# Nine matrix frames beside seven row frames in a graph kernel's build loop, with the first and the last block taken out of it

## Chip, cores, metric

The kernel runs on one core of a Trainium2 chip. The metric is the device time of one execution in microseconds. Three executions of the kernel before are given with their median, and one more was profiled.

## What is computed

The input is a graph of N = 3125 nodes with 64 features each and E = 103125 directed edges, sorted by their target `dst`. Each edge has a source `src`, a type out of 16 and a weight. Four layers follow each other, each with a residual and a layer norm:

```python
x = _layernorm(x + _L0_gnn_ref(x, L0_gnn_weight, src, dst, edge_type_16), axis=-1)
x = _layernorm(x + _L1_gnn_ref(x, edge_index, 3125, L1_gnn_W, L1_gnn_b), axis=-1)
x = _layernorm(x + _L2_gnn_ref(x, edge_index, edge_weight), axis=-1)
x = _layernorm(x + _L3_gnn_ref(x, edge_index, edge_weight, L3_gnn_fc_w, L3_gnn_bias, L3_gnn_prelu_a), axis=-1)
```

Layer 0 adds for each edge `x[src] @ weight[type]` into row `dst`. Layer 1 takes the mean of x over the incoming edges, then two linear maps. Layer 2 adds `weight * x[src]` into `dst`. Layer 3 applies the same weighted sum four times, takes absolute differences of the results, and ends in a linear map, a bias and a PReLU.

## The kernel before

**Idea.** The kernel builds the graph's matrices as dense fp32 matrices in DRAM, `weights_t` (summed edge weights) and `counts_t` (edge counts), 25 chunks of 125 nodes each way, and then multiplies by them: one product with the counts (layer 1), five with the weights (layers 2 and 3). Layer 0 needs no matrix: `rel_rows` in DRAM holds x @ weight[r] for all nodes and types, GpSimd gathers from it the row of each edge with indirect DMAs, 128 edges in each (a tile; there are 806), and TensorE adds the rows up by target with a selection matrix.

**Setup.** SP and ScalarE load x and the edges. TensorE computes the rows of `rel_rows` (`y_unit`, L1322), ScalarE and VectorE copy them (L699, L872), SP stores them (L517). TensorE turns the edge arrays (L1340), VectorE makes tables from them: places in the stage (`tab_frame`), the frames after which a block is complete (`tab_end`), first chunks of the row blocks (`tab_c0`). `tables_ready` is given; then VectorE checks that the edges spread evenly enough for the fixed windows (L950 to L973), writes `tab_flag` and gives `flag_ready`. With the reference's edges the flag is 0, and the general path behind `If(flag > 0)` is not taken.

**The loop.** 12 iterations (`LOOPS`) of 16 matrix frames (2 * `SF`) and 14 row frames (2 * `KF`). A matrix frame takes four tiles of edges: VectorE makes one-hot matrices of the sources (L1017) and of the keys (L1020), ScalarE multiplies the keys by the edge weights (L742) and casts the source matrix (L746), TensorE multiplies them into two banks (`frame_sums`, L1424, 12 passes), VectorE adds the frame's first node into the stage (L997, L998), and ScalarE copies the others into the stage in SBUF (`put_out`, L735, L736), once per frame. The stage is a ring of two blocks of 125 nodes. When a block is complete, SP stores both its matrices with ten DMAs (L528) and waits for them (L540); then the block's half is free (`blk_free`), for which VectorE waits in `first_node`. A row frame takes four gathered tiles: VectorE makes the selection (L1033), TensorE adds the rows into a bank (`frame_rows`, L1435, 16 passes). Seven row frames are a block of rows; there are 29 (`NB`). At the end of one, VectorE takes out its sum (`block_out`, L1004 to L1007), TensorE shifts it to its chunk (L1408), and VectorE adds it to `acc` (`block_add`, L1013). `gathered` holds two blocks of rows, and GpSimd waits for `rel_done` of the block two earlier, row frame by row frame:

```python
for b in range(MID):
    gather(b)

pool.wait_ge(flag_ready, 1)
...
for b in range(MID, NB):
    gather(b)
```

A tail of ten more matrix frames with seven row frames (`AHEAD`) follows the loop. It brings 202 matrix frames and the row blocks 0 to 24 to their end (`MID` = 25).

**The late stage.** Chunks 0 to 19 of `acc` are then final. VectorE normalises them (`norm(0, ...)`), TensorE turns them (`x1_turned`, L1498), ScalarE copies them (L793, behind `stage_free`, which SP gives after the last store), and TensorE runs 36 slices of the count product (`slice_sums`, L1517), spread between the 27 row frames of blocks 25 to 28, while SP loads slices of `counts_t` into a ring of five (L557, L559). After the last gather comes `norm(1, ...)` of chunks 20 to 24 (its last step is L1166), which gives `x_ready`. Then nine late count slices follow, the mean, the norm of layer 1 (its step L1235 frees product 1), and the products.

**The products.** A product has 45 slices (`SEQ`, L1593), of 9 column groups by 5. Three groups, 15 slices, stay resident in SBUF over all five products; the other 30 pass through the ring. SP's order after `x_ready` is fixed: `keep(0)` (five resident slices), two ring loads, `keep(1)`, three ring loads, after `own_put` `keep(2)`, then the other ring loads, each behind the use of its place. `by_nodes` (L1545) comes at slice 33 and at the end.

## Time and profile before

| | us |
|---|---|
| median of three executions | 1544.34 |
| lowest and highest of them | 1542.35, 1546.32 |
| the profiled execution, its own time | 1544.52 |
| its span in the profile | 1542.8 |
| busy: TensorE, VectorE, ScalarE, GpSimd | 1159.4, 794.0, 781.4, 778.7 |
| mean granted clock of TensorE | 0.923 of full speed |

A span is shorter than the execution's time by what lies around it, 1.7 us here. The busy times are means over very different stages, and say little by themselves; the views of the stages say more. PE is TensorE, DVE is VectorE, ACT is ScalarE, POOL is GpSimd, and SPq is SP's queue of DMA issues.

### The profile page before, as it was taken

What the parts mean: (1) busy time and instruction counts of PE and PEld (TensorE: products, weight loads), DVE (VectorE), ACT (ScalarE), POOL (GpSimd) and SP (SyncE); (2) the same over time, 40 slices, a digit from 0 to 9 for tenths busy, and PEclk for the clock granted to TensorE, in tenths of its full rate; (3) what the DMA queues carried; (4) which work ended last, traced back from release to release, by engine and by line L of the source; (5) the groups of instructions that cost most, each with busy time, mean ns of one, the idle gap of its engine ahead of it and who ended that gap; (6) DMA issues with size and microseconds to landing.
All of it is one profiled execution on the core that took longest, in us unless ns stands there. A gap on an engine that the chain in (4) does not pass through costs nothing.

```text
span 1542.8 us, 30196 instructions
## 1 busy us (share of the span) xinstructions
PE 1159.4 (75%) x9706; PEld 804.2 (52%) x9707; DVE 794.0 (51%) x2019; ACT 781.4 (51%) x1594; POOL 778.7 (50%) x842
## 2 busy tenths in 40 slices
PE   6576676766676776777666675597759999999994
PEld 3355555555555655555555554344425555555544
DVE  3686867777686768777776877221500200000215
ACT  4497868788787879778787886000000100000011
POOL 3377777777777777777777777775000000000000
PEclk9699989899998989999898998799779999999998
DMA  9438879787787979797777789999899889898971
GB/s 284 150 54 124 124 101 132 112 123 110 110 124 108 129 114 134 110 132 109 112 109 110 110 129 137 275 396 375 327 420 363 334 341 359 315 386 297 398 259 30
DMA packets 235673, 307.25 MB, mean 199 GB/s; under 512 B 189213, under 2 KB 192561, under 8 KB 235553
## 3 DMA queue, kind: packets, MB, share of 16 engines
q1 hardware_dynamic: 206473, 278.38, 70.3%
q0 software_dynamic: 26176, 26.63, 10.5%
q10 hardware_dynamic: 2904, 0.94, 0.4%
q8 instruction: 40, 0.66, 0.2%
q14 instruction: 80, 0.66, 0.2%
HBM read 211.95 MB, written 93.91 MB: 198 GB/s over the span
## 4 chain that ended last, share of the span: by engine, by line
PE 31%; POOL 31%; DMA 16%; issue 12%; DVE 4%; SPq 4%; ACT 2%; ACTq 1%; DVEq 0%; POOLq 0%
POOL body L647 31%; PE ps L1593 21%; DMA body<-rel_rows,body 6%; DMA body<-weights_t 3%; PE ps L1424 3%; DMA body<-counts_t 3%; PE ps L1517 3%; SPq L528 2%; DMA counts_t<-body 2%; PE ps L1322 1%; PE ps L1435 1%; ACT body L742 1%; PE ps L1545 1%; SPq L563 1%; DMA counts_t_last<-body 1%
## 5 line engine op out<-in xcount | busy, mean ns | idle before, releaser
L647 POOL DMA_INDIRECT body<-rel_rows,body x806 | 766.4, 951 | 246.0 <-issue 240.5
L1424 PE MATMUL ps<-body 128*128 128x175 f32 (+5 forms) x2418 | 493.6, 359 | 186.1 <-ACT body L742 175.7
L1424 PEld LDWEIGHTS ps<-body 128*128 128x128 f32 (+1 forms) x2418 | 382.0, 174 | 267.0 <-issue 212.5
L742 ACT ACTIVATE body<-body 128x175 f32<-128x175 bf16 (+3 forms) x808 | 327.5, 477 | 106.0 <-DVE body L1020 71.9
L1593 PE MATMUL ps<-body 128*64 128x375 f32 (+1 forms) x2250 | 356.5, 462 | 24.1 <-DMA body<-weights_t 22.3
L1593 PEld LDWEIGHTS ps<-body 128*64 128x64 f32 x2250 | 190.5, 136 | 181.7 <-issue 109.3
L1020 DVE TENSOR_SCALAR body<-body 128x175 bf16<-128x175 f32 (+3 forms) x808 | 243.6, 363 | 0.7 <-issue 0.6
L735 ACT COPY body<-ps 128x950 f32 x203 | 197.7, 974 | 78.8 <-DVE body L998 77.6
L1435 PE MATMUL ps<-body 128*64 128x65 f32 x3224 | 150.5, 234 | 93.2 <-DMA body<-rel_rows,body 88.3
L1435 PEld LDWEIGHTS ps<-body 128*64 128x64 f32 x3224 | 124.9, 144 | 138.8 <-issue 112.0
L773 ACT COPY y_t<-ps 128x375 f32<-128x375 f32 (+1 forms) x45 | 20.2, 450 | 314.5 <-PE ps L1593 314.5
L997 DVE TENSOR_TENSOR body<-body,ps 128x50 f32 x203 | 50.4, 248 | 222.7 <-PE ps L1424 214.0
L1017 DVE TENSOR_TENSOR body<-ps,body 128x512 f32<-128x512 f32 x202 | 137.3, 680 | 0.3 <-DVE ps L984 0.3
L998 DVE COPY body<-ps 128x475 f32 x203 | 132.2, 651 | 0.0
L1033 DVE TENSOR_TENSOR body<-ps,body 128x512 f32<-128x512 f32 x175 | 119.2, 681 | 7.8 <-issue 7.6
L746 ACT CAST body<-body 128x512 bf16<-128x512 f32 x202 | 121.8, 603 | 0.0
L1266 DVE COPY body<-ps 128x1024 f32<-128x1024 f32 (+1 forms) x6 | 5.9, 990 | 211.0 <-PE ps L1545 211.0
L736 ACT COPY body<-ps 128x475 f32 x203 | 114.0, 561 | 0.0
L1517 PE MATMUL ps<-body 128*64 128x375 f32 (+1 forms) x450 | 86.4, 466 | 5.4 <-DMA body<-counts_t 3.9
L1028 DVE TENSOR_SCALAR body<-body 128x128 f32<-128x128 f32 x106 | 23.5, 297 | 68.1 <-PE ps L1435 67.1
L1517 PEld LDWEIGHTS ps<-body 128*64 128x64 f32 x450 | 35.8, 136 | 42.1 <-issue 24.7
L802 ACT COPY y_t<-ps 128x375 f32<-128x375 f32 (+1 forms) x9 | 4.0, 449 | 84.9 <-PE ps L1517 84.9
(191 smaller groups left out, 409.7 us busy)
## 6 DMA issues: line engine op xcount, KB each, us to landing
body<-weights_t SPq DMA_DIRECT2D x140, 937.5 KB, 9.4
weights_t<-body SPq DMA_DIRECT2D x120, 312.5 KB
counts_t<-body SPq DMA_DIRECT2D x120, 312.5 KB
body<-counts_t SPq DMA_DIRECT2D x40, 937.5 KB, 10.7
body<-rel_rows,body POOLq DMA_INDIRECT x806
rel_rows<-body SPq DMA_DIRECT2D x12, 1024.0 KB, 5.9
body<-weights_t_last SPq DMA_DIRECT2D x25, 312.5 KB, 3.2
weights_t_last<-body SPq DMA_DIRECT2D x5, 312.5 KB
```

The source lines that it names most:

```text
L647: pool.indirect_dma_start(out=gathered[:, b % 2, G * k + s, 0:F], out_offset=None, in_=y_dram[:, :], in_offset=bass.IndirectOffsetOnAxis(a ...
L735: act.copy(stage[:, :, :, bass.ds(q + 1, FW - 1)], frame)
L742: last = act.activation(key_w[:, b, KO[s]:KO[s] + KW[s]], key_b[:, b, KO[s]:KO[s] + KW[s]], ACT.Copy, scale=e_stage[:, half, s0 + s, 2:3])
L746: act.copy(sel_b[:, b, :, :], sel_f[:, b, :, :]).then_inc(sel_ready, 1)
L998: v.tensor_copy(stage[:, 1, :, bass.ds(q2 + 1, FW - 1)], ps[:, 2 * b + 1, 0:FC].rearrange("p (d c) -> p c d", c=CH)[:, :, 1:FW]).then_inc( ...
L1017: v.tensor_tensor(sel_f[:, b, :, :], numbers(G), e_stage[:, half, s0:s0 + G, 0:1].to_broadcast([P, G, P]), ALU.is_equal).then_inc(self_rea ...
L1020: last = v.tensor_scalar(key_b[:, b, KO[s]:KO[s] + KW[s]], iota_f[:, CH * SUB[s][0]:CH * SUB[s][1]], e_stage[:, half, s0 + s, 1:2], None, ...
L1033: v.tensor_tensor(dsel[:, b, :, :], numbers(G), d_stage[:, half, G * k:G * k + G].unsqueeze(2).to_broadcast([P, G, P]), ALU.is_equal).then ...
L1424: last = pe.matmul(ps[:, 2 * b + m, CH * SUB[s][0]:CH * SUB[s][1]], sel[:, b, s, :], key[:, b, KO[s]:KO[s] + KW[s]], start=(s == 0), stop= ...
L1435: last = pe.matmul(ps[p:p + P // 2, 6 + half, 0:D1], dsel[:, b, s, p:p + P // 2], gathered[:, half, G * k + s, :], start=(k == 0 and s == ...
L1517: last = pe.matmul(o, x1[:, c, :], m[:, :, ci, :], start=(c < ends[0] + 2), stop=(c >= ends[1] - 2))
L1593: last = pe.matmul(o, x[:, c, :], m[:, :, ci, :], start=(c < 2), stop=(c >= CH - 2))
```

## The change

Five things are done, all in one step.

- **Loop.** `SF` goes from 8 to 9, `LOOPS` from 12 to 11: 11 iterations of 18 matrix frames and 14 row frames. Four matrix frames are left for the tail, with seven row frames (`AHEAD` = 1, 2, 2, 2). The loop handles the row blocks 1 to 22, the tail block 23 (`MID` = 24); blocks 24 to 28, 34 row frames, are left for the late stage.
- **First block.** Row block 0 isn't gathered from `rel_rows`. At the start GpSimd gathers its 28 tiles of rows of x itself, before its small weight loads. After the tables VectorE makes for each tile a selection by target and type (up to 20 nodes by 16 types, 320 columns), TensorE adds the rows into four banks, ScalarE and VectorE copy these sums, and 64 passes over the 16 relation weights give the block's sum. Only then does the loop start. The gathers from `rel_rows` start with block 1.
- **Check of the tables.** In VectorE's order it stands now behind the loop, in front of the tail, with two more bounds for block 0. `flag_ready` comes there.
- **Last block.** Block 24 of the matrices isn't stored and loaded: ScalarE copies its weights and VectorE its counts to `last_w` and `last_c`; the count sums of the last group read `last_c`, its weights are stored to DRAM later, after the first five count loads. The last group comes first among the early count slices. `stage_free` is gone.
- **Resident slices.** They get places of their own (`PLACES`). Seven of the 15 are loaded among the count slices (after count loads 5, 8, ... 23). After `x_ready` come four, then five ring loads, two more, six ring loads, and the last two.

```diff
-SF = 8
+SF = 9
-LOOPS = 12
+LOOPS = 11
-ROWS = 2 * KF * LOOPS
-AHEAD = [0, 1, 1, 0, 1, 1, 0, 1, 1, 1]
-MID = NB - 4
+ROWS = 2 * KF * LOOPS + KF
+AHEAD = [1, 2, 2, 2]
+MID = NB - 5
+ZS, ZB, ZW = 4, 11, 20
+Z_NODES = [(max(ZS * t - ZB, 0), ZS * t - ZB + ZW) for t in range(NT)]
+PLACES = [0, 1, 2, 9, 10, 13, 14, 7, 8, 3, 4, 5, 6, 11, 12]
+EARLY = 7
...
+        KEEP_AT = [5 + 3 * j for j in range(EARLY)]
+        EARLY_GROUPS = [GROUPS - 1] + list(range(GROUPS - 1))
+        COUNTS = [slice_ for slice_ in FIRST_ORDER if slice_[0] != GROUPS - 1]
...
+            sp.dma_start(z_src[:, :], src_in[0:NT * P].rearrange("(t p) -> t p", p=P)).then_inc(z_src_loaded, 16)
...
-            for i in range(CH):
+            for i in range(CH - 1):
...
-            sp.sem_inc(stage_free, 1)
+            sp.wait_ge(last_made, 2)
...
+            for n, (g, cg) in enumerate(COUNTS):
+                if n >= CG:
+                    sp.wait_ge(slice_used, CG + n)
+                sp.dma_start(ring[:, n % CG, :], counts_t[0][g, cg]).then_inc(landed[n % CG], 16)
+                if n == CG - 1:
+                    for a in range(CG):
+                        sp.dma_start(weights_t[1][a].rearrange("p (c s) -> p c s", s=BLK), last_w[:, CI * a:CI * a + CI, :]).then_inc(last_stored, 16)
+                if n in KEEP_AT:
+                    j = KEEP_AT.index(n)
+                    if PLACES[j] in (9, 10):
+                        sp.wait_ge(last_stored, 16 * CG)
+                    keep(j)
...
             sp.wait_ge(x_ready, 1)
-            keep(0)
-            load(1, 0)
-            load(1, 1)
-            keep(1)
-            for n in range(2, CG):
-                load(1, n)
+            for j in range(EARLY, 11):
+                keep(j)
+            for n in range(CG):
+                load(1, n, True)
             sp.wait_ge(own_put, 2)
-            keep(2)
+            for j in range(11, 13):
+                keep(j)
             for n in range(CG, len(STREAM)):
                 load(1, n)
+                if n == 2 * CG:
+                    for j in range(13, RES * CG):
+                        keep(j)
...
+            pool.wait_ge(z_idx_made, 1)
+            for t in range(NT):
+                pool.indirect_dma_start(out=z_rows[:, t, 0:F], out_offset=None, in_=x_in[:, :],
+                                        in_offset=bass.IndirectOffsetOnAxis(ap=z_idx[:, t:t + 1], axis=0)).then_inc(rows_landed[0][t // G], 16)
...
-            for b in range(MID):
+            for b in range(1, MID):
                 gather(b)
...
+            act.wait_ge(z_used, NT)
+            act.copy(z_sums[0:D1, 0:2 * ZN, :].rearrange(FLAT), ps[0:D1, 0:2, :].rearrange(FLAT)).then_inc(z_copied, 1)
...
+            act.copy(last_w[:, :, :], stage[:, 0, :, FW:FW + BLK]).then_inc(last_made, 1)
...
+            for t, (a, b) in enumerate(Z_NODES):
+                if t >= 2:
+                    v.wait_ge(z_used, t - 1)
+                v.tensor_scalar(z_sel[:, t % 2, 0:RELS * (b - a)], iota_f[:, 0:RELS * (b - a)], float(RELS * a), z_key[:, t:t + 1], ALU.add, ALU.is_equal).then_inc(z_sel_ready, 1)
+            v.wait_ge(z_used, NT)
+            v.tensor_copy(z_sums[0:D1, 2 * ZN:Z_END, :].rearrange(FLAT), ps[0:D1, 2:4, :].rearrange(FLAT)[:, 0:RELS * (Z_END - 2 * ZN)]).then_inc(z_copied, 1)
+            v.wait_ge(z_through, 1)
...
+            with v.Fori(0, LOOPS) as it:
+                for j in range(2 * SF):
...
             tiles_min, tiles_max = dmin[0:1, 0:NF * G], dmax[0:1, 0:NF * G]
...
             v.sem_inc(flag_ready, 1)
...
-            with v.Fori(0, LOOPS) as it:
-                for j in range(2 * SF):
...
+            v.tensor_copy(last_c[:, :, :], stage[:, 1, :, FW:FW + BLK]).then_inc(last_made, 1)
...
+            for t, (a, b) in enumerate(Z_NODES):
+                pe.wait_ge(z_sel_ready, t + 1)
+                if t % G == 0:
+                    pe.wait_ge(rows_landed[0][t // G], 16 * G)
+                for bank in range(a // ZN, -(-b // ZN)):
+                    c, d = max(a, ZN * bank), min(b, ZN * bank + ZN)
+                    last = pe.matmul(ps[0:D1, bank, RELS * (c - ZN * bank):RELS * (d - ZN * bank)], z_rows[:, t, :],
+                                     z_sel[:, t % 2, RELS * (c - a):RELS * (d - a)], start=bank not in banks, stop=(t == NT - 1), skip_group_check=True)
+                    banks.add(bank)
+                last.then_inc(z_used, 1)
+            pe.wait_ge(z_copied, 2)
+            pe.wait_ge(z_one_step, 3)
+            for r in range(RELS):
+                for p in (0, P // 2):
+                    last = pe.matmul(ps[p:p + P // 2, 6, 0:D1], z_sums[0:D1, p:p + P // 2, r], rel_one[0:D1, r, :], start=(r == 0), stop=(r == RELS - 1))
+            last.then_inc(z_through, 1)
```

## Rows read from the trace of the kernel before

**Rows 1.** The page's DMA share in 40 slices; windows: busy us (count) per engine, clock, DMA, GB/s.
```profile
DMA  9438879787787979797777789999899889898971
...
300.00:400.00 100.00, 70.16 (x645) 56.72 (x644) 78.32 (x204) 84.93 (x176) 75.62 (x81) 0.98 0.86 123
1120.00:1140.00 20.00, 11.30 (x55) 4.49 (x52) 0.00 (x0) 0.47 (x1) 0.00 (x0) 0.74 1.02 422
```

**Rows 2.** Line L647, GpSimd's gathers: ns min/median/max, first and last start us, idle before.
```profile
L647 POOL DMA_INDIRECT body<-rel_rows,body x806: 941/947/1574, 58.5 to 1069.4; - x162
...
  issue: 240.5, 788
```

**Rows 3.** Line L735, ScalarE's eviction, once per frame, in five stretches.
```profile
L735 ACT COPY body<-ps x9: 964/972/981, 92.4 to 122.5; 128x950 f32 x9
...
L735 ACT COPY body<-ps x3: 964/977/981, 99.7 to 106.5; 128x950 f32 x3
...
L735 ACT COPY body<-ps x13: 965/977/983, 143.7 to 191.4; 128x950 f32 x13
...
L735 ACT COPY body<-ps x3: 962/972/979, 204.6 to 216.5; 128x950 f32 x3
...
L735 ACT COPY body<-ps x3: 964/973/981, 485.0 to 496.3; 128x950 f32 x3
```

**Rows 4.** Waits over the whole span: us in total, times, longest.
```profile
PE ps L1435 <- DMA body<-rel_rows,body: 88.3, 50, 5.3
...
ACT body L742 <- issue: 32.1, 12, 4.7
```

**Rows 5.** Timeline at a turn of the loop: start us, us, engine, line.
```profile
488.94 1.62 ACT L742 ACTIVATE body<-body 128x175 f32<-128x175 bf16 x4 [2.52 <-issue]
...
490.70 7.03 PE L1424 MATMUL ps<-body 128*128 128x175 f32 x24 [3.16 <-ACT body L742]
```

**Rows 6.** Timeline of the setup: VectorE's tables and check, GpSimd's idle time, the loop's start.
```profile
52.32 0.40 DVE L922 TENSOR_SCALAR body<-body 128x202 f32<-128x202 f32 x1
...
57.69 0.20 POOL L640 MEMSET body<- 128x56 f32 x1 [44.40 <-DMA rel_rows<-body]
...
58.11 1.89 DVE L950 TENSOR_TENSOR body<-body 1x808 f32<-1x808 f32 x2
...
65.01 0.14 DVE L973 TENSOR_SCALAR tab_flag<-body 1x1 int32<-1x1 f32 x1
...
66.89 0.69 DVE L1017 TENSOR_TENSOR body<-ps,body 128x512 f32<-128x512 f32 x1 [0.34 <-DVE ps L984]
```

**Rows 7.** The page's DMA queues: packets, MB, share of 16 engines.
```profile
q0 software_dynamic: 26176, 26.63, 10.5%
```

**Rows 8.** Timeline: two row frames of TensorE inside the loop.
```profile
404.55 1.13 PE L1435 MATMUL ps<-body 128*64 128x65 f32 x16 [4.34 <-DMA body<-rel_rows,body]
...
408.83 0.69 PE L1435 MATMUL ps<-body 128*64 128x65 f32 x16
```

**Rows 9.** Lines L528 and L540, SP's store of a block and its end (last start us).
```profile
L528 SPq DMA_DIRECT2D weights_t<-body x5: 359/659/1188, 887.5 to 890.2; - x5
...
L540 SPq EVENT_SEMAPHORE  x2: 17/17/17, 880.1 to 912.4; - x2
```

**Rows 10.** Timeline: VectorE's last step before x_ready, and before product 1.
```profile
1083.06 0.49 DVE L1166 TENSOR_TENSOR body<-body,ln_r 128x320 f32<-128x320 f32 x1
...
1110.69 1.23 DVE L1235 TENSOR_TENSOR body<-body,ln_r 128x1024 f32<-128x1024 f32 x1
```

**Rows 11.** The chain that ended last, in product 1: start us, us, what.
```profile
1122.61 25.31 DMA body<-weights_t
...
1148.05 42.60 PE ps L1593 x249
...
1191.16 1.86 PE ps L1545 x61
```

**Rows 12.** DMA queues from 480 to 492 us, around a turn of the loop.
```profile
q14 instruction: 4, 0.03, 0.9%
```

More of the change, by code:

```diff
@@ L183, in build @@
         xt = body.take([P, PAIRS, P])
+        z_src = body.take([NT, P], I32)
+        z_src_f = body.take([NT, P])
+        z_key_f = body.take([NT, P])
         assert body.at <= stage_end
+        body.restart()
+        z_sums = body.take([P, P, RELS])
+        assert body.at <= 3 * TG * P * 4
+        body.at = 3 * TG * P * 4
+        rel_one = body.take([P, RELS, D1])
+        assert body.at <= 5 * TG * P * 4
         body.at = stage_end
         y_rows = body.take([P, YB, 2, RELS * F])
+        e_gid = body.take([P, TP], I32)
+        dsel = body.take([P, 2, G, P])
+        d_stage = body.take([P, 2, NT])
+        iota_f = body.take([P, 512])
+        iota_p = body.take([P, 1])
+        blk_row = body.take([P, NB + 1])
+        blk_sum = body.take([P, D1])
+        blk_turn = body.take([P, 2, P])
+        tab_c0 = body.take([1, NB + 1], I32)
+        late_dst = body.take([P, NT * (NB - MID)])
+        live_end = body.at
         e_all = body.take([P, TP, 4])
@@ L214, in build @@
         t_v = body.take([1, 2, NF * G])
-        t_w = body.take([1, 3 * G])
-        t_l = body.take([1, 3 * G])
+        t_w = body.take([1, 3 * G + 2])
+        t_l = body.take([1, 3 * G + 2])
+        t_z = body.take([1, 2 * NT])
         t_x = body.take([1, 2])
@@ L220, in build @@
         tab_frame = body.take([1, NF + 1], I32)
-        tab_c0 = body.take([1, NB + 1], I32)
         tab_lo = body.take([1, CH], I32)
@@ L422, in roots_in @@
             return 2 * (n - 1) + i + 1
[L424 removed]
+        EARLY_GROUPS = [GROUPS - 1] + list(range(GROUPS - 1))
+        FIRST_ORDER = [(g, cg) for g in EARLY_GROUPS for cg in range(CG - 1)] + [(g, CG - 1) for g in range(GROUPS)]
+        COUNTS = [slice_ for slice_ in FIRST_ORDER if slice_[0] != GROUPS - 1]
+        assert all(FIRST_ORDER.index(slice_) == n + CG - 1 for n, slice_ in enumerate(COUNTS)) and len(COUNTS) % CG == 0
         STORE = 2 * CG * 16
@@ L545, in _ @@
                 sp.sem_inc(x_stored, 1)
-                for i in range(CH):
+                for i in range(CH - 1):
                     sp.wait_ge(x_built, i + 1)
@@ L1349, in bounds @@
                 last.then_inc(bound_put, 1)
-            for u in range(8):
+            for u in range(2):
+                y_unit(u)
+            pe.wait_ge(z_idx_made, 1)
+            for u in range(2, 8):
                 y_unit(u)
@@ L1508, in slice_sums @@
                 g, cg = FIRST_ORDER[n]
[L1509 to L1513 removed]
+                late = n >= (CG - 1) * GROUPS
+                bank = (g if late else EARLY_GROUPS.index(g)) % 2
+                ends = (FIRST_C, CH) if late else (0, FIRST_C)
+                if g < GROUPS - 1:
+                    s = n - (CG - 1)
+                    pe.wait_ge(landed[s % CG], 16 * (s // CG) + 16)
+                    m = ring[:, s % CG, :].rearrange("p (b c d) -> p b c d", b=GB, d=BLK)
+                else:
+                    pe.wait_ge(last_made, 2)
                 for ci in range(CI):
                     c = cg * CI + ci
[L1516 to L1517 removed]
+                    half = slice(F * (c % 2), F * (c % 2) + F)
+                    if g < GROUPS - 1:
+                        last = pe.matmul(ps[half, bank, 0:GN].rearrange("p (b d) -> p b d", d=BLK), x1[:, c, :], m[:, :, ci, :],
+                                         start=(c < ends[0] + 2), stop=(c >= ends[1] - 2))
+                    else:
+                        last = pe.matmul(ps[half, bank, 0:BLK], x1[:, c, :], last_c[:, c, :], start=(c < ends[0] + 2), stop=(c >= ends[1] - 2))
                 last.then_inc(slice_used, 1)
```

273 lines of the change are left out of this document (160 added, 113 removed).

## Prediction

> **What bounds the kernel now.** I read the profile in the order in which time passes. First the stretches: the span has a setup up to about 67 us, a loop over the graph's edges up to about 950 us, a stage of late gathers and count sums up to x_ready at 1083.6 us, and five matrix products up to the end [rows 1]. In the loop no engine is full: from 300 to 400 us ScalarE is busy for 85 us, VectorE for 78, TensorE for 70. So the bound is a queue or a chain.
>
> The second view is GpSimd's gathers. They begin at 58.45 us and run to 1069.4 us, 806 of them, and the idle time ahead of one is nearly always "issue" (240.5 us in 788 of 806 places [rows 2]), so GpSimd was hardly ever held: (1069.37 - 58.45) / 805 = 1.256 us per gather, so 35.2 us for a block of rows of 28 gathers, and that is the clock of loop and late stage alike. The loop handles eight matrix frames beside one block of rows, so it is paced at 35.2 / 8 = 4.40 us per matrix frame.
>
> The third question is how fast matrix frames go when they don't wait for a gather, since the change asks nine of them per block. ScalarE's eviction L735 runs once per frame. In a stretch without waits nine of them start between 92.4 and 122.5 us, eight periods: 3.76 us per frame, with seven row frames among them; beside the one frame that has no row frame two periods take 6.8 us; a stretch with small waits gives 47.7 / 12 = 3.98 [rows 3]. At the turn of the loop two periods take 216.5 - 204.6 = 11.9 us and 496.3 - 485.0 = 11.3 us [rows 3]. ScalarE sits there for 2.5 us with "issue" (32.1 us in 12 places, one for each turn [rows 4]), and after it 24 matmuls take 7.03 us [rows 5], where 24 in the clean stretch fit into 7.5 us beside all else: TensorE stood for 3.2 us ahead of them and starts cool. The rest of what the loop takes is a wait of TensorE for gathers that have not landed: 88.3 us in 50 places [rows 4].
>
> **The change, part by part.**
>
> *Block 0 in front of the loop.* Removed: 28 gathers behind rel_rows, 35.2 us of GpSimd's queue. Added: 28 gathers from x, in GpSimd's empty time (it idles for 44.4 us up to 57.7 [rows 6]). At 1.256 us they run from about 7 to 42 us; the twelve small weight loads go behind them, and land about when TensorE asks for them (a delay of 0 to 1 us). The gathers also load the DMA engines, in the slice where these are nearly full (9 tenths, then 4 [rows 1]). Software gathers take 10.5% of 16 engines over the span [rows 7], so 28 of them 0.105 x 1543 x 28 / 806 = 5.6 us. Bounds for the setup: 0 (absorbed in the second slice) and 6. I take 2.
>
> Then a serial phase is put in front of the loop. 28 selections of up to 320 columns: VectorE's nearest row is 0.40 us for 202 columns [rows 6]; I take 0.48. With two buffers a pair of steps is one selection, one matmul pair on TensorE and two handoffs. TensorE will be cool: 16 row matmuls took 1.13 us cool and 0.69 warm [rows 8]. That gives 0.6 us a step (bounds 0.42 and 0.8), 16.8 us. Two copies side by side 1.0 us, 64 passes of row-sized matmuls 2.8 warm to 4.5 cool, I take 3.8, handoffs 0.8: together 22.4 us (16 to 29). Against this VectorE's check of the tables (L950 to L973, 58.1 to 65.2 us, 7.1 us [rows 6]) leaves the front. VectorE's first L1017 moves from 66.9 to 66.9 - 7.1 + 22.4 + 2 + 0.2 = 84.4 us.
>
> *The loop.* Its iteration now has 18 matrix and 14 row frames. GpSimd's pace would be 2 x 35.2 = 70.3 us. The frames' own pace: 30.1 us for eight frames with seven row frames, plus one more frame without a row frame, 3.4 us, 33.5 us per half; the turn adds 11.6 - 6.8 = 4.8 us. That makes 67.0 + 4.8 = 71.8 us (bounds 70.3, the gathers' pace, and 76.4, with every frame at 3.98). So the frames become the bound, by a little. 11 iterations take 790 us, and VectorE leaves the loop about 2 us sooner than that: 84.4 + 788 = 872. Stores of finished blocks stay hidden: one takes 912.4 - 887.5 = 24.9 us [rows 9], and by the reference's edges seven or eight frames lie between the frame that frees a block and the one that needs it, 26 us or more. If that cover goes, it costs 1 to 2 us per block.
>
> *Where the time of GpSimd goes now.* The table check is moved past the loop, and with it `flag_ready`. GpSimd waits for it between gather(MID - 1) and gather(MID). Its blocks 1 to 23 are through at 60.5 + 23 x 35.2 = 870 us at the earliest; the flag comes at 872 + 7.1 + 0.8 (two new bounds) + 1 (leaving the loop) = 881. Behind that wait stand all 134 late gathers, and behind VectorE's check the four frames of the tail. So x_ready = 881 + 0.5 + 133 x 1.256 + (1083.6 - 1069.4) = 1062.7 us, 20.9 us earlier than before [rows 10]. A gain of 35.2 was possible; about 12 us are lost to the flag, 2 to the setup. The late stage has 34 row frames of 0.7 us and 36 count slices of 43 / 25 = 1.7 us, 85 us of TensorE, and 39 loads of 2.3 us, 90 us of DMA. Both begin some 25 us after the flag (tail, first norm, copies), and end before the last gather lands, 167 us after it.
>
> *Last block on chip.* The last block's store, 25 us like the others [rows 9], stands now between the loop and the first count sum. It is replaced by two copies of some 3.3 us (3125 elements; 0.97 us for 950 [rows 3]). Nothing of this counts, since GpSimd's gathers run through it both before and after; it only brings the count sums forward.
>
> *Seven resident slices early.* TensorE could start product 1 at 1110.7 + 1.2 = 1111.9 us [rows 10], but the chain waits on weights_t until 1147.9 us [rows 11]. Then it runs through to by_nodes at 1191.2, the last 25 of 33 slices in 43 us. All 33 would take 43 x 33 / 25 = 57 us, and by_nodes would come at 1169: 22 us were lost. The load that ended the wait was the 21st after x_ready, the first of the second ring round (15 resident ones stand ahead of it). After the change nine loads less stand ahead of it (seven early, two moved behind n = 10). At 937.5 KB and 422 GB/s [rows 1] one takes 2.27 us: 20.5 us less. The two moved ones can cost 1 us later. I take 19.5 (bounds 15 and 24). The seven loads themselves lie in the late stage, where DMA has some 50 us free (167 - 25 - 90).
>
> **Sum.** -20.9 - 19.5 = -40.4 us. The profiled execution took 1544.52 us around a span of 1542.8; its median of three runs is 1544.34, the same for this purpose. 1544.5 - 40.4 = 1504.1, so 1504 us.
>
> **Rivals.**
> 1. *The gathers stay the bound.* If the frames manage 70.3 us or less per iteration and the setup is short, the flag comes before block 23 is gathered, and x_ready moves by 35.2 less 2: -33 - 19.5 gives 1492 us. For it: with gathers landed far ahead some waits vanish even from the clean stretch. Against it: the flag needs the whole loop plus 9 us, and is later than 870 even at 70.3 us per iteration (865 then) once the setup phase takes 5 us more than I count.
> 2. *Slower: the matrix frame's own pace is the 4.40 us of now.* Then an iteration takes 18 x 4.40 = 79.2 us, the flag comes at 962, and the time is 1504 + 11 x 7.4 = 1585 us. It decides from 75.5 us per iteration on, where (75.5 - 71.8) x 11 eats the gain. For it: the frames of the stretch at 3.98, and that ScalarE is at 85% already. Against it: the clean stretch at 3.76 [rows 3], and the 88.3 us of waits for landings [rows 4], about the size of what (4.40 - 3.76) x 192 = 123 us less 12 turns of 4.8 asks for.
> 3. *The turn of the loop gets dearer.* The rows show four instruction packets at a turn [rows 12], and ScalarE idle for 2.5 us there. If the longer body needs two packets more at each turn, and these come at half the price or the whole of it, 1 or 2 us each, it adds 22 to 44 us: 1526 to 1548.
> The Trainium skill (Runtime: NRT & Kernel Launch, "Instruction fetch mechanics") says that a taken branch whose target is outside the current window forces a fetch before execution goes on; by that rule each of the 11 turns pays, and a longer body pays more if it reaches over one more fetch. The trace agrees in the place of the packets; the price above is from the rows alone.
> 4. *The resident slices don't pay* (product 1 waits for the next load in line): 1518 to 1524 us.
>
> **How the numbers follow.** Forecast (the flag late, 1492 to 1517): 0.55. Rival 1: 0.13. Rival 4: 0.1. Rival 3: 0.12. Rival 2 in full or in part: 0.1. The range: downwards rival 1 with product 1 at its better bound (1492 - 5 = 1487); upwards the forecast with setup +7, product 1 +5 and the loop at 73.6 us per iteration, midway to its upper bound (+20), which is 1536 and takes in rival 4 and half of rival 3. Rival 2, the loop's upper bound and the rest of rival 3 lie outside. A measurement of this kernel can tell about 0.3%, 4.6 us, from no change. Faster 0.84, same 0.05, slower 0.11.
>
> **What would show it.** In the profile of the changed kernel: the first L1017's counterpart at 78 to 91 us; evictions 3.7 to 3.8 us apart and 71.8 us per iteration; nearly no wait of row matmuls for rel_rows in the loop; one idle gap of GpSimd of about 10 us before gather(24), ended by VectorE; last gather at about 1048 us; the wait for weights_t in product 1 down from 25 us to under 6. The prediction is wrong if GpSimd shows no such gap, if gaps come inside the loop (GpSimd held by rel_done), or if an iteration takes over 74 us.

## The result and the profile after

The changed kernel takes **1598.07 us** (median of 4 runs, 1594.94 to 1598.85) against 1544.41 for the kernel before in the same comparison: a ratio of 1.0345, 95% interval 1.0331 to 1.0358. It was forecast at 1504 us, 94 us less. The profiled execution has a span of 1595.9 us.

Read in the order of the prediction, the setup comes first. The timeline shows 28 selections and 64 passes, and then VectorE's first step of the loop (before: the last row of [rows 6]):

```profile
63.02 0.39 DVE L1052 TENSOR_SCALAR body<-body 128x320 f32<-128x320 f32 x1 [0.53 <-PE ps L1536]
...
80.47 3.99 PE L1544 MATMUL ps<-body 65*64 65x65 f32 x64 [1.13 <-DVE body L1054]
...
86.10 0.69 DVE L1098 TENSOR_TENSOR body<-ps,body 128x512 f32<-128x512 f32 x1 [0.34 <-DVE ps L1065]
```

The loop begins at 86.1 us, 84.4 was forecast. Its pace is in ScalarE's eviction, once per matrix frame (instructions, ns min/median/max, first and last start; it answers to [rows 3]):

```profile
L820 ACT COPY body<-ps x199: 962/972/987, 90.5 to 976.5; 128x950 f32 x199
```

198 periods are 11 iterations of 18 frames: (976.5 - 90.5) / 11 = **80.5 us** each, where 71.8 was forecast. The frames between did not get slower: behind the first one of an iteration (5.3 us) they are mostly 3.3 to 4.6 us apart, 3.86 on average (4.19 before, with its waits for gathers), and eight periods from 99.9 us on take 129.3 - 99.9 = 29.4 us, where [rows 3] have 30.1. The time is at the turn. This is the timeline of the second turn, ScalarE, VectorE and SyncE:

```profile
236.22 3.93 SPq L591 DMA_DIRECT2D weights_t<-body  x5
...
240.20 10.95 SPq L591 DMA_DIRECT2D counts_t<-body  x5
...
241.98 0.98 ACT L820 COPY body<-ps 128x950 f32 x1
242.85 0.57 ACT L821 COPY body<-ps 128x475 f32 x1
...
250.02 0.69 DVE L1098 TENSOR_TENSOR body<-ps,body 128x512 f32<-128x512 f32 x1 [8.37 <-issue]
...
258.92 1.62 ACT L827 ACTIVATE body<-body 128x175 f32<-128x175 bf16 x4 [15.49 <-issue]
...
260.69 1.67 PE L1576 MATMUL ps<-body 128*128 128x175 f32 x4 [16.77 <-ACT body L827]
```

ScalarE ends its frame at 243.4 and waits for nothing that the profile shows, for 15.5 us; VectorE does so for 8.4 us; TensorE waits for ScalarE. While they stand, the ten DMAs of a block's store, issued from 236.2 us on, are moving. Of instruction packets, the view of DMA queues shows two between 246 and 249 us, none from 249 to 255, two between 255 and 257: VectorE goes on after the first two, ScalarE after the second two. (The trace doesn't say to which engine a packet belongs.) The trace's packet times show the same at all ten turns: ScalarE goes on 1.5 to 3.3 us after the end of an instruction packet, whether it stood for 4.7 or for 15.5 us, and no instruction packet of the loop takes longer than 1.4 us itself. So the time is lost before these packets move. The row for 246 to 249 us:

```profile
q14 instruction: 2, 0.02, 3.0%
```

The waits over the span say it in sums (before, [rows 4], ScalarE's line had 32.1 us in 12 places, 4.7 at most):

```profile
POOL body L726 <- issue: 261.7, 753, 32.3
...
ACT body L827 <- issue: 97.5, 9, 15.5
POOL body L726 <- PE ps L1587: 85.6, 25, 14.7
...
DVE body L1098 <- issue: 45.8, 7, 9.1
```

The table is worked out from the evictions' start times. A turn is the period between the last eviction of one iteration and the first of the next; beside it stands when the last block's store ahead of it, or over it, began.

| turn of the changed kernel | 1 | 2 | 3 | 4 | 5 | 6 | 7 | 8 | 9 | 10 |
|---|---|---|---|---|---|---|---|---|---|---|
| period, us | 17.2 | 19.0 | 15.1 | 8.3 | 9.7 | 18.0 | 14.8 | 8.2 | 10.7 | 17.5 |
| store began before the last eviction by, us | 2.3 | 5.8 | 14.8 | 23.2 | 28.7 | 5.8 | 13.6 | 23.8 | 27.6 | 1.9 |

A store takes some 25 us [rows 9]. Where it began less than 15 us before the turn and so lies over it, the turn takes 14.8 to 19.0 us; where it is nearly or wholly through, 8.2 to 10.7 (at the turns of 9.7 and 10.7 the next store began 1.9 and 1.6 us after the last eviction). In the kernel before, the eleven turns take 5.8 to 8.1 us, and their stores began 22.8 to 27.7 us ahead of each. Even there the store shows: at the seven turns where its end (L540) came 0.3 to 2.0 us before the last eviction they take 5.8 to 6.6 us, at the four where it came 1.1 to 2.8 us after it 7.2 to 8.1. The distance is no chance: a block ends every 202 / 25 = 8.1 frames, and 16 frames are nearly two blocks, so store and turn keep their distance. With 18 frames they drift against each other.

Behind the loop, GpSimd's long gap is a single row, as forecast, but later and longer (32.3 us; 11 forecast), since VectorE gives the flag only once the loop has ended. Inside the loop GpSimd was held too, by row frames that came late: 71.5 us of the 85.6 above fall between 85 and 900 us.

```profile
974.26 0.99 POOL L726 DMA_INDIRECT body<-rel_rows,body  x1 [32.27 <-issue]
```

From this gather on the forecast's steps hold. It said 1062.7 - 881 = 181.7 us from flag to x_ready; it took 182.7 (974.3 to 1157.0). In product 1 the chain that ended last shows 12.5 us of weights_t where 25.3 stood [rows 11] (under 6 forecast):

```profile
1205.71 12.48 DMA body<-weights_t
1218.23 25.68 PE ps L1754 x159
1244.43 1.86 PE ps L1706 x61
```

by_nodes comes 1244.4 - 1157.0 = 87.5 us after x_ready. Before it was 1191.2 - 1083.6 = 107.6 us, so product 1 gained 20.1 us (19.5 forecast): the wait is 12.8 us shorter, and 159 matmuls stand behind it instead of 249, so it also comes later in the product.

### The profile page after: what moved, and what is told of

Read it like the earlier page. It is cut to its first block, busy times and chain, and to the rows that moved or that the text cites. A ratio compares the mean times of both kernels' runs of the same rounds, so it can differ in the third digit from the quotient of the medians.

```text
span 1595.9 us, 30291 instructions
## 1 busy us (share of the span) xinstructions
PE 1158.1 (73%) x9741; PEld 801.5 (50%) x9742; DVE 810.9 (51%) x2073; ACT 783.5 (49%) x1593; POOL 779.7 (49%) x843
## 2 busy tenths in 40 slices
DMA packets 229203, 304.47 MB, mean 191 GB/s; under 512 B 182667, under 2 KB 186043, under 8 KB 229035
## 4 chain that ended last, share of the span: by engine, by line
PE 39%; issue 18%; DVE 12%; ACT 9%; POOL 8%; DMA 6%; DVEq 4%; ACTq 2%; SPq 2%; POOLq 0%
PE ps L1754 20%; PE ps L1576 13%; POOL body L726 8%; ACT body L827 7%; DVE body L1101 5%; DMA body<-weights_t 3%; DVEq L545 2%; DMA counts_t<-body 2%; SPq L591 2%; PE ps L1675 1%; PE ps L1536 1%; PE ps L1448 1%; DVE body L1078 1%; ACTq L545 1%; DVE body L1114 1%
## 5 line engine op out<-in xcount | busy, mean ns | idle before, releaser
L726 POOL DMA_INDIRECT body<-rel_rows,body x778 | 738.9, 950 | 347.3 <-issue 261.7
L1576 PE MATMUL ps<-body 128*128 128x175 f32 (+5 forms) x2418 | 476.5, 350 | 321.2 <-ACT body L827 299.3
L1576 PEld LDWEIGHTS ps<-body 128*128 128x128 f32 (+1 forms) x2418 | 371.1, 169 | 402.1 <-issue 352.7
L1754 PE MATMUL ps<-body 128*64 128x375 f32 (+1 forms) x2250 | 351.6, 459 | 8.8 <-DMA body<-weights_t 6.2
L1754 PEld LDWEIGHTS ps<-body 128*64 128x64 f32 x2250 | 189.4, 135 | 162.6 <-issue 92.0
L1587 PE MATMUL ps<-body 128*64 128x65 f32 x3112 | 140.2, 233 | 44.7 <-DMA body<-rel_rows,body 34.7
L1098 DVE TENSOR_TENSOR body<-ps,body 128x512 f32<-128x512 f32 x202 | 137.6, 681 | 55.1 <-issue 45.8
L1587 PEld LDWEIGHTS ps<-body 128*64 128x64 f32 x3112 | 114.5, 142 | 90.0 <-issue 80.1
L1114 DVE TENSOR_TENSOR body<-ps,body 128x512 f32<-128x512 f32 x161 | 109.7, 682 | 5.3 <-issue 5.3
L1675 PE MATMUL ps<-body 128*64 128x375 f32 x400 | 92.4, 555 | 0.2 <-issue 0.2
L1109 DVE TENSOR_SCALAR body<-body 128x128 f32<-128x128 f32 x134 | 29.6, 301 | 84.4 <-PE ps L1587 80.7
L1675 PEld LDWEIGHTS ps<-body 128*64 128x64 f32 x400 | 41.3, 158 | 32.3 <-issue 23.7
## 6 DMA issues: line engine op xcount, KB each, us to landing
weights_t<-body SPq DMA_DIRECT2D x120, 312.5 KB
counts_t<-body SPq DMA_DIRECT2D x120, 312.5 KB
body<-weights_t_last SPq DMA_DIRECT2D x25, 312.5 KB, 2.7
weights_t_last<-body SPq DMA_DIRECT2D x5, 312.5 KB
```

What stands on the lines that cost most here:

```text
L726: pool.indirect_dma_start(out=gathered[:, b % 2, G * k + s, 0:F], out_offset=None, in_=y_dram[:, :], in_offset=bass.IndirectOffsetOnAxis(a ...
L1098: v.tensor_tensor(sel_f[:, b, :, :], numbers(G), e_stage[:, half, s0:s0 + G, 0:1].to_broadcast([P, G, P]), ALU.is_equal).then_inc(self_rea ...
L1114: v.tensor_tensor(dsel[:, b, :, :], numbers(G), d_stage[:, half, G * k:G * k + G].unsqueeze(2).to_broadcast([P, G, P]), ALU.is_equal).then ...
L1576: last = pe.matmul(ps[:, 2 * b + m, CH * SUB[s][0]:CH * SUB[s][1]], sel[:, b, s, :], key[:, b, KO[s]:KO[s] + KW[s]], start=(s == 0), stop= ...
L1587: last = pe.matmul(ps[p:p + P // 2, 6 + half, 0:D1], dsel[:, b, s, p:p + P // 2], gathered[:, half, G * k + s, :], start=(k == 0 and s == ...
L1675: last = pe.matmul(ps[half, bank, 0:GN].rearrange("p (b d) -> p b d", d=BLK), x1[:, c, :], m[:, :, ci, :], start=(c < ends[0] + 2), stop=( ...
```

## The experiments

Twelve kernels ran, in three sets of four. The first set asked whether the turn is the place, and whether the length of the loop's body, the store over the turn, or the flag is the cause. All times are medians; ratios are to the kernel before in the same set, with 95% intervals.

| run | what it is | us | ratio |
|---|---|---|---|
| e1 | loop of eight, the other parts of the change | 1525.96 | 0.9878 [0.9857, 0.9900] |
| e2 | changed, table check in front again | 1571.85 | 1.0174 [1.0151, 1.0197] |
| e3 | before, ScalarE's body 32 instructions longer | 1544.30 | 0.9997 [0.9987, 1.0008] |
| e4 | changed, no stores of blocks | 1524.81 | 0.9879 [0.9860, 0.9898] |
| e5 | changed, store two DMAs at a time | 1559.03 | 1.0081 [1.0054, 1.0108] |
| e6 | e5 with the check in front | 1533.55 | 0.9928 [0.9900, 0.9956] |
| e7 | e1 without early slices | 1525.37 | 0.9886 [0.9855, 0.9918] |
| e8 | before, stores two frames later | 1669.70 | 1.0802 [1.0777, 1.0827] |
| e9 | changed without early slices | 1614.07 | 1.0450 [1.0433, 1.0468] |
| e10 | e4 with the check in front | 1497.97 | 0.9702 [0.9686, 0.9718] |
| e11 | e1, store two DMAs at a time | 1524.94 | 0.9874 [0.9857, 0.9890] |
| e12 | changed, store five DMAs at a time | 1591.54 | 1.0299 [1.0281, 1.0316] |

**e1, the loop of eight with the other parts.**

```diff
-SF = 9
+SF = 8
-LOOPS = 11
+LOOPS = 12
-AHEAD = [1, 2, 2, 2]
-MID = NB - 5
+AHEAD = [0, 1, 1, 0, 1, 1, 0, 1, 1, 1]
+MID = NB - 3
```

> The change with its loop left at eight matrix frames to seven row frames (12 iterations of 16 frames, so blocks 1 to 25 are summed before the late part instead of 1 to 23); first block in front, last block on chip and early resident slices stay. Theory A (the extra time of the changed loop sits in its turn: a longer body that is fetched from memory, and a body of 18 frames whose turn drifts into the store of a block): turns fall back to 5.8 to 8.5 us between the two evictions, an iteration takes 70 to 71 us (GpSimd's pace again, 35.2 us per block), GpSimd has no gap over 3 us for the flag, x_ready at about 1051 us, total 1488 to 1500 us. Rival B (the matrix frames themselves are slower in the new kernel, by the 0.48 us each that 80.5 us over 18 frames would mean): iteration 71.5 us or more with frames 4.4 us apart everywhere, flag at about 952 us, total about 1503 us or more, and no shorter turns. Rival C (loop of nine is innocent, the front phase or the late part costs the time): total stays above 1560 us.

Turns of 7.3 to 11.7 us (a store now begins some 21.5 us ahead of a turn, and its last 4 us or so lie over it), 69.1 us per iteration (70 to 71 given), last gather at 1034.7 us (1069.4 before): the loop was indeed what cost the changed kernel its time. But the total, 1526 us, missed the 1488 to 1500. The gathers end 35 us sooner and product 1 starts no sooner. That is taken up by e7.

**e2, the check of the tables in front again.** The block of L1136 to L1168 moves ahead of the selections.

> The change with VectorE's check of the tables put back in front of the loop (ahead of the selections for the first block), all else as in the change. The gap of 33 us of GpSimd ahead of gather(24) must go; gather(24) then waits for nothing but its buffer. Theory A: the loop is untouched at 80 to 81 us per iteration and starts 7 to 8 us later; blocks are freed by the frames at 40 us each, so GpSimd is about one and a half blocks behind anyway and the last gather comes 15 to 30 us sooner; total 1570 to 1585 us, so still slower than before. Rival D (the position of the flag is the main cost): total falls by 33 us or more, to 1565 or less.

The loop stays at 80.0 us per iteration, the gap is gone, the last gather comes 24 us sooner (1119.8 for 1143.5), and 26 us are won. The flag alone doesn't explain the loss.

**e3, a longer body in the kernel before.**

```diff
+                    for _ in range(2):
+                        act.sem_inc(act_passed, 1)
```

> The kernel before, with two semaphore increments more per frame in ScalarE's loop (272 to 304 instructions of a body, as long as the changed one's; VectorE's and TensorE's bodies as they were; loop of eight, stores of blocks where they were). Theory A1 (the length of the body is what costs): turns rise from 5.8-8.1 us to 9 us or more, ScalarE's idle time with 'issue' at a turn from 2.5 us to 5 us or more. Theory A2 (length costs little, the overlap with the store of a block does it): turns stay below 8.5 us, total within 5 us of before. The increments themselves take under 0.1 us each, so with A2 no more than 3 us per iteration hidden behind GpSimd's pace.

No difference: turns of 6.1 to 7.9 us. More length on ScalarE alone, by semaphore instructions, costs nothing that can be seen. The bodies of VectorE and TensorE, which are longer in the changed kernel as well (366 traced instructions for 331, and 448 for 425), stayed as they were, so this run doesn't test their length.

**e4, no stores of blocks.**

```diff
-                for m, to in enumerate((weights_t, counts_t)):
-                    for cg in range(CG):
-                        sp.dma_start(block_view(to, i)[cg], stage[...]).then_inc(done, 16)
+                sp.sem_inc(done, 16 * 2 * CG)
```

> The change without the stores of finished blocks (two matrices of blocks 0 to 23 are not written, and the later loads read stand-in rows of the same size, so the products are made with other numbers); the loop's own work and instructions stay the same. Theory A2 (the store's transfers that overlap the turn hold up the fetch of instructions): the turns of 14 to 19 us all fall to 10 us or less, ScalarE's idle at a turn below 6 us, the iteration from 80.5 to 74 or 75 us, total 50 to 75 us below the change. Theory A1 (length alone): turns stay as they were, 8 to 18 us, total within 15 us of the change. Rival E (stores hold the frames through a full buffer, not through the fetch): iteration falls too, but the gaps that vanish are those of a wait on SyncE, not those put down to issue.

The late loads read other rows of the same size in place of the matrices. This is the clearest run. Every one of the ten turns takes 7.6 to 8.0 us, with the loop's instructions of the changed kernel, and about as many packets in the queue q14 of instructions (122 in the span, 126 in the changed kernel, 80 before). An iteration takes (900.9 - 91.0) / 11 = 73.6 us, and the total falls by 73.3 us. The evictions, and a turn in the timeline:

```profile
L824 ACT COPY body<-ps x199: 962/971/988, 91.0 to 900.9; 128x950 f32 x199
```

```profile
157.56 0.56 ACT L825 COPY body<-ps 128x475 f32 x1
162.68 1.62 ACT L831 ACTIVATE body<-body 128x175 f32<-128x175 bf16 x4 [4.56 <-issue]
...
164.71 0.97 ACT L824 COPY body<-ps 128x950 f32 x1
```

4.6 us with issue in place of up to 15.5. The loop is 76 us shorter than in the changed kernel: 61 us of it at the ten turns, nearly all the rest at the frames between (3.77 us apart on average for 3.86). GpSimd's waits for a free buffer fall from 85.6 us to 4.9, while its gap for the flag stays:

```profile
POOL body L730 <- issue: 265.8, 769, 31.6
ACT body L831 <- issue: 42.6, 10, 4.6
...
POOL body L730 <- PE ps L1591: 4.9, 9, 2.0
```

Taking out the stores takes out every transfer of the loop but the gathers, so it could still be that fetches suffer from any traffic alike. The second set asks for the mechanism, for the rival in which only long bodies suffer, and for the part of e1 that was missing.

**e5, the same store, two DMAs at a time.**

```diff
+                for n in range(2 * CG):
+                    m, cg = n // CG, n % CG
+                    if n > 1:
+                        sp.wait_ge(blk_half[n % 2], 16 * CG * i + 16 * (n // 2))
+                    sp.dma_start(...).then_inc(blk_half[n % 2], 16)
```

> The change, with the ten DMAs of a block's store issued no more than two at a time (each waits until the one before the last has landed); all ten are still moved, and the store still overlaps the turn of the loop of nine. Before this run: without any store the turns are 7.6 to 8.0 us and the iteration 73.6 us; with ten DMAs queued at once the turns are 14 to 19 us where a store lies over them, and two rounds of instruction packets come 8 us apart. Theory Q (a fetch waits behind the store's queued packets): turns fall to 8 to 11 us, iteration to 74 to 76 us, total 1530 to 1555 us. Theory R (the fetch shares the DMA engines' time with whatever moves, however little is queued): turns stay at 14 us or more where a store lies over them, total within 15 us of the change (1583 to 1613), or more if the store takes over 31 us and holds VectorE.

The six turns with a store over them take 9.8 to 11.5 us in place of 14.8 to 19.0, with the same bytes moved; the iteration takes 77.2 us (74 to 76 given). The second turn again, now with 8.0 us of issue:

```profile
236.68 0.98 ACT L828 COPY body<-ps 128x950 f32 x1
...
246.14 1.62 ACT L835 ACTIVATE body<-body 128x175 f32<-128x175 bf16 x4 [8.02 <-issue]
```

The total, 1559 us, is 4 us above the range given. The frames between the turns did not get faster (3.86 us apart, as in the changed kernel), and VectorE waits 10.4 us in all for a free block (7.1 there).

**e8, the kernel before with its stores moved onto the turn.**

```diff
-                sp.wait_ge(evicted, frames)
+                sp.wait_ge(evicted, frames + 2 if i < 22 else frames)
```

> The kernel before, with the stores of blocks 0 to 21 held back by two matrix frames more (VectorE and ScalarE untouched). A store then runs from about 18 us before the turn to 7 us after it, where it ended 1 us before it. Theory A2 (a store over the turn holds the fetch of the loop's instructions): turns rise from 5.8-8.1 us to 11 us or more, ScalarE's idle with issue at them to 5 us or more, though the bodies are as short as ever; total 15 to 70 us above before, of which up to 1.5 us per block by VectorE's wait for a free block. Rival F (only the long bodies of the loop of nine suffer): turns stay below 9 us and the total within 15 us.

The short bodies suffer just as much: turns of 11.7 to 19.2 us, 80.98 us per iteration of 16 frames. The timeline of the second turn and the waits over the span:

```profile
202.44 11.08 SPq L528 DMA_DIRECT2D counts_t<-body  x5
...
212.43 0.97 ACT L735 COPY body<-ps 128x950 f32 x1
...
224.89 1.21 ACT L742 ACTIVATE body<-body 128x175 f32<-128x175 bf16 x3 [11.04 <-issue]
```

```profile
ACT body L742 <- issue: 120.3, 11, 15.7
...
DVE body L997 <- SPq L540: 96.1, 12, 11.0
```

ScalarE's issue time went from 32.1 to 120.3 us. The total rose by 125 us, more than the 70 given: VectorE waited for a free block for 8 us at each of 12 places, where I had counted 1.5. The store's cover was as short as forecast (26 us of frames for 25 us of store); two frames less and it is a wait on top.

**e6, both repairs.** The edits of e5 and e2 together.

> As the run with two DMAs of a store at a time, and VectorE's check of the tables back in front of the loop. Both repaired at once: under theory Q GpSimd has no gap for the flag (it was 32.5 us without the stores) and hardly any for buffers, last gather at 1038 to 1050 us, x_ready 1052 to 1065, total 1495 to 1515 us, below the loop of eight with the other three parts (1526). Under theory R the total stays at 1560 to 1580 us.

1533.6 us, 0.7% better than before, but not the 1495 to 1515. Turns still take 8.9 to 11.2 us, and GpSimd waits 50.9 us in 22 places for buffers that the frames free. An iteration takes 76.3 us, in e10, which has no stores, 72.9, and 11 x 3.5 us is about the 36 us between their totals: even two DMAs at a time leave the stores with a price, in turns and frames.

**e7, e1 without early resident slices** (`EARLY = 0`).

> The loop of eight with the other parts of the change (1526 us, last gather at 1034.7 but product 1 only from 1111 us), now with none of the seven resident slices loaded early. Theory L (from the end of the loop to product 1 the kernel is bound by its loads of 0.94 MB, so the seven early ones cost there what they save later): x_ready comes 12 to 17 us sooner, by_nodes of product 1 at the same time within 4 us, total 1522 to 1530 us. Rival M (the chain of count sums or norms binds, loads are hidden): x_ready stays, product 1 gets its 20 us back, total 1543 to 1548 us.

The total is the same within the interval. VectorE's first step behind the last count sum comes 17.5 us sooner, in e1 first and in e7 second:

```profile
1101.44 1.23 DVE L1374 TENSOR_TENSOR x<-ps,rdeg 128x1024 f32<-128x1024 f32 x1 [1.36 <-PE ps L1708]
```

```profile
1083.99 1.22 DVE L1374 TENSOR_TENSOR x<-ps,rdeg 128x1024 f32<-128x1024 f32 x1 [1.36 <-PE ps L1708]
```

and the chain in product 1 then waits 26 us for its weights and gives it all back, so that the last stretch begins at 1142.3 us, in e1 at 1143.5:

```profile
1081.92 25.89 DMA body<-weights_t
1107.94 6.28 PE ps L1756 x20
...
1142.32 25.65 PE ps L1756 x159
```

So in the loop of eight the loads bind from the end of the loop to 1143 us (DMA share 0.95 from 960 to 1085 us and 0.99 from 990 to 1150 in e1), and the 35 us that the gathers gained are hidden behind them. No run made these loads fewer or smaller, so this rests on the full DMA engines and on e7's exchange of one wait for the other. The third set tests this on the changed kernel, and puts sizes on the rest.

**e9, the changed kernel without early slices** (`EARLY = 0`).

> The change as it is (loop of nine), with none of the seven resident slices loaded early. In the loop of eight with the other parts these seven loads were worth nothing (1525.4 us without, 1526.0 with), as the loads of the late part bound it there. Theory L': in the change itself the late part waits for gathers (last one at 1143.5 us, its norm's matmuls at 1164), the loads have room, and the seven loads bring what the change's product 1 gained: x_ready the same within 3 us, by_nodes later by 14 to 20 us, total 1610 to 1619 us. Rival: they are worth nothing here too, total 1595 to 1601 us.

There they do pay: 1614.1 us, 16.0 us more. In its profile x_ready comes at 1152.3 us and by_nodes at 1257.6, 105.3 us later (87.5 in the changed kernel); as its loop was 5 us shorter, by_nodes moved by 13.2 us, a little less than the 14 to 20 given. The same seven loads are worth 16 us where gathers bind the late part and nothing where loads do.

**e10, no stores and the check in front.** The edits of e4 and e2 together.

> The change without the stores of finished blocks (two matrices of blocks 0 to 23 are not written, later loads read stand-in rows of the same size) and with VectorE's check of the tables back in front of the loop. Against the run without stores (1524.8 us, GpSimd idle 32.5 us for the flag, last gather at 1066.9): the gap goes, the loop starts 7.9 us later, iteration 73.6 us as before; last gather at 1036 to 1042 us, x_ready at 1050 to 1058. If gathers then still bind: total 1492 to 1502 us. If the late loads bind, as in the loop of eight: last count sum 5 to 25 us after the gathers allow it, total 1503 to 1518 us.

1498 us, in the range for bound by gathers. It isn't a version to use, as the matrices are missing; it is the changed kernel with both the stores and the late flag away.

**e11, e1 with two DMAs at a time.** The edit of e5 in e1.

> The loop of eight with the other three parts, and stores of blocks two DMAs at a time. There a store begins 21.5 us before the turn and ends 3 us after it, and the turns take 7.3 to 11.7 us. Theory Q gives turns of 6 to 8 us, an iteration 1 us shorter in the frames; but GpSimd's 1.256 us per gather is the pace (no gap over 3 us in 806 gathers), so last gather at 1034 to 1037 and total 1522 to 1530 us, no change against 1526. If the frames did set the end of the loop, and the loads behind it the rest, the total falls to 1510 to 1518.

1524.9 us, no change, as the pace there is GpSimd's; the turns took 7.5 to 9.6 us, not 6 to 8. Their mean is 8.6 us, as in e1, so where only the end of a store lies over the turn, issuing it in portions brought nothing; theory Q expected a gain there.

**e12, five DMAs at a time.**

```diff
+                    if n == CG:
+                        sp.wait_ge(blk_half[0], 16 * CG * (i + 1))
```

> The change with a block's store issued five DMAs at a time (the second five wait until the first five have landed), between the ten at once of the change (turns with a store over them 14.8 to 19.0 us, total 1598 us) and the two at a time (9.8 to 11.5 us, 1559 us). Theory Q (a fetch waits behind what is queued ahead of it): turns with a store over them 11 to 16 us, total 1570 to 1590 us. Theory Q' (it is enough that something is always in flight, and two at a time only helped by its pauses): turns as with two at a time, 1555 to 1565 us.

The six turns take 12.7 to 17.4 us, between the others; the total is 1.5 us above the range of the queue theory. The means of these six turns (1, 2, 3, 6, 7, 10):

| DMAs of a store issued at once | none | 2 | 5 | 10 |
|---|---|---|---|---|
| mean of the six turns, us | 7.7 | 10.8 | 14.9 | 16.9 |
| all ten turns, us | 77 | 100 | 128 | 138 |
| us per iteration | 73.6 | 77.2 | 80.1 | 80.5 |

The last row is (last - first eviction) / 11. In all four runs the period behind the last iteration holds the check of the tables (10.9 to 11.4 us; 3.4 in e10, where it stands in front).

## Why the prediction was wrong, step by step

- **What bounds before** held: e3 left the total where it was, and in e1 28 gathers fewer from rel_rows brought the last one 34.7 us sooner (35.2 by GpSimd's pace). The frames' own pace held as well: in e4 the 176 periods that are neither a turn nor the first of an iteration are 3.77 us on average, and the forecast had (67.0 - 6.8) / 16 = 3.76.
- **Block 0 in front** held: 86.1 us for 84.4, selections 0.39 us (0.48 taken), passes 3.99 (3.8), gathers from 5.5 to 40.6 us (7 to 42).
- **The loop is the step that failed**, "33.5 us per half; the turn adds 11.6 - 6.8 = 4.8 us. That makes 67.0 + 4.8 = 71.8". The price of a turn was read from turns over which no store or only its last 1 to 3 us lay, and carried to a loop where six of ten lie under one. The ten turns sum to 138.4 us, 61 more than in e4, and the iteration took 80.5 us, beyond the bound of 76.4. A smaller part of the miss is also at the turn: even without stores the turn and the period behind it take 7.7 + 5.3 = 13.0 us, where the forecast had 11.6, so 14 us over the ten turns. The sentence "Stores of finished blocks stay hidden" failed with it. They hid from the frames that need the buffer (7.1 us of waits for them in all), but not from the fetch of instructions. I priced that step by its waits for data alone. Two of the signs that were to show the prediction wrong came: an iteration over 74 us, and GpSimd held inside the loop.
- **The flag** held as a mechanism and moved with the loop: 93 us later than forecast (974.3 for 881). Of this, 2 us are the front and 89 the loop (886 us, less 7.5 for the check that its last period holds, against 790). The wait was 32 us and not 11; e2 shows 26 us of the total hanging on it with the stores in place, e4 against e10 27 us without them.
- **From the flag to x_ready** held (182.7 for 181.7). **Product 1** held (20.1 for 19.5), but not its sign, a wait under 6 us (12.5). By the profile of e9 the seven early loads bring 105.3 - 87.5 = 17.8 us of it. The rest goes with the other changes of the order there, which weren't tried singly.
- **The sum.** 1598.1 - 1504 = 94 us. Of this, 73.3 us are the stores (e4 against the changed kernel), and 1524.8 - 1504 = 21 us are missing without them. In e4 the flag comes at 898.7 us, 18 late: 2 from the front, 12 from the loop (810 - 7.5 against 790), which is its dearer turns, and some 3 between the loop's last frames and the flag; the last 3 us come later.
- **The range.** Its upper end took 73.6 us per iteration as midway between 71.8 and 76.4, which is 74.1; the end would be 1541 then, still far below the result.
- **The rivals.** Rival 3 had the place, the turn, with 0.12, and a quarter to a half of the price of the whole miss. Its cause, a longer body, is at most the smaller part of it: 61 us at the turns go with the stores, and e8 shows the same stall with short bodies. The 1.6 us by which e4's turns (7.7) exceed the turns before that no store touched (6.1 on average) may be its share. No run lengthens all three bodies alone, so this part stays open. Rival 2 came nearest in time (79.2 us per iteration, 1585) by a mechanism that isn't there: the frames between the turns kept their pace. Rivals 1 and 4 are out.

The Trainium skill (Runtime: NRT & Kernel Launch, "Instruction fetch mechanics") says that a taken branch to a target outside the current window must wait for a fetch by DMA. The runs agree in that the idle times of ScalarE and VectorE put down to issue that are over 3 us all lie at the turns of the loop. Of the instruction packets only a part does: in the changed kernel's loop 54 of 117 lie within 3 us of a turn's two evictions, and before 46 of 70. What decided here was how long such a fetch takes: VectorE stood for 8.4 us at turn 2 under a store.

The rows for it stood in the profile of before: at every turn a store had begun 23 to 28 us ahead and lasts 25 us, and the turns are 1.4 us longer on average where its end comes late. A margin so steady and so thin is a fact that a change of the loop's length has to be held against.

Of the versions that do the whole computation the fastest are e1, e7 and e11 (1525 to 1526 us, 1.2% below before), which can't be told apart. e7 is the simplest of them: the loop of eight, block 0 in front, the last block on chip, no early slices.

## What to carry to other kernels

- At each turn of this kernel's loop engines stood until instructions had come by DMA. Before changing how many steps a turn has, look at what is being moved at the turns now, and at what will be then; periods that match (16 frames, two blocks of 8.1) may be what keeps a hidden transfer harmless.
- Ask of each gain what binds the stage it lands in: seven early loads brought 16 us in one version and none in another, and 35 us of gathers went the same way.

## What the runs showed of the hardware

- With ten DMAs of 312.5 KB queued, ScalarE stood for up to 15.5 us at a turn and VectorE for 9.1, against 4.6 us for ScalarE without stores, where VectorE shows no such idle time over 2 us at all. The dependence on how many are queued (7.7, 10.8, 14.9, 16.9 us) fits a fetch that waits behind what is queued ahead of it; e11, where portions brought nothing, doesn't. It flattens between five and ten. A reason for that may be that the pause in the middle stretches the store over more of the turn (26.8 us on average for 25.2); this wasn't tried apart.
- These stores move in small packets. The page of the changed kernel counts 182667 under 512 B, that of e4 25227, so a store has (182667 - 25227) / 24 = 6560 of them:

```profile
DMA packets 229203, 304.47 MB, mean 191 GB/s; under 512 B 182667, under 2 KB 186043, under 8 KB 229035
```

```profile
DMA packets 71759, 227.63 MB, mean 150 GB/s; under 512 B 25227, under 2 KB 28603, under 8 KB 71595
```

  Whether larger packets would let a fetch through sooner wasn't tried, so the mechanism stays open in this point: queued packets, or queued small packets.
- TensorE's clock was lower in the kernel with the long stalls. From 85 to 910 us the windows show a granted clock of 0.90 in the changed kernel and 0.95 in e4 (after the times: busy us and count for each engine, clock, DMA share, GB/s):

```profile
85.00:910.00 825.00, 528.08 (x4527) 425.66 (x4526) 578.31 (x1509) 636.44 (x1320) 564.77 (x599) 0.90 0.76 110
```

```profile
85.00:910.00 825.00, 575.92 (x5007) 465.15 (x5006) 641.03 (x1693) 696.42 (x1446) 598.64 (x634) 0.95 0.14 26
```
